# A graph network on one core: the logit rows through a padded tile and a DRAM scratch instead of eight broadcast transposes

**Profile.** How to read it: one execution, slowest core, us unless ns; L and a number is a source line. 1 busy time by engine, 2 the same in 40 slices (tenths; PEclk the granted TensorE clock), 3 DMA queues, 4 the chain that set the end, 5 groups by cost and what they waited for, 6 DMA issues and landing times.

```text
span 678.1 us, 14796 instructions
## 1 busy us (share of the span) xinstructions
PE 660.4 (97%) x4820; PEld 626.1 (92%) x4820; DVE 441.3 (65%) x1354; ACT 343.2 (51%) x816; POOL 390.3 (58%) x443
## 2 busy tenths in 40 slices
PE   8999999999999999999999999999999999999991
PEld 8899989999899988999899998999989999899980
DVE  4736765767647677477665676666765767646476
ACT  5924583346734376263852638425583346713343
POOL 4895678417863288534875257832678417834303
PEclk9999999999999999999999999999999999999996
DMA  8528217253262613526153361625517244322332
GB/s 309 173 89 286 62 43 251 89 172 132 95 217 77 231 63 124 186 77 233 61 170 139 108 237 50 199 95 161 202 41 258 86 158 138 93 93 88 101 115 72
DMA packets 59434, 94.46 MB, mean 139 GB/s; under 512 B 5392, under 2 KB 21904, under 8 KB 59408
## 3 DMA queue, kind: packets, MB, share of 16 engines
q1 hardware_dynamic: 58992, 93.87, 41.7%
q10 hardware_dynamic: 416, 0.27, 0.1%
HBM read 85.72 MB, written 8.39 MB: 139 GB/s over the span
## 4 chain that ended last, share of the span: by engine, by line
PE 95%; ACT 2%; DVE 1%; DMA 1%; issue 1%; POOL 0%; SPq 0%; DVEq 0%; POOLq 0%
PE hop L1001 9%; PE hop L1003 9%; PE hop L1002 9%; PE hop L1080 9%; PE hop L1079 9%; PE hop L1081 8%; PE gen L1001 8%; PE gen L1003 8%; PE gen L1002 7%; PE misc L1001 2%; PE misc L1003 2%; PE misc L1002 2%; PE si_b L1193 2%; PE si_b L1194 2%; PE hop L1193 2%; PE hop L1194 2%
## 5 line engine op out<-in xcount | busy, mean ns | idle before, releaser
L398 POOL TENSOR_TENSOR a_lo<-m_unit,a_hi 128x512 fp32r<-128x512 f32 x128 | 164.0, 1297 | 32.0 <-ACT a_hi L546 20.8
L1001 PE MATMUL hop<-z_cat,a_hi 128*128 128x256 f32 x512 | 144.8, 283 | 0.0
L1003 PE MATMUL hop<-z_cat,a_lo 128*128 128x256 f32 x512 | 144.1, 281 | 0.0
L1002 PE MATMUL hop<-z_cat,a_hi 128*128 128x256 f32 x512 | 144.0, 281 | 0.0
L1080 PE MATMUL hop<-y_cat,a_hi 128*128 128x258 f32 x480 | 136.0, 283 | 0.0
L1079 PE MATMUL hop<-y_cat,a_hi 128*128 128x258 f32 x480 | 135.8, 283 | 0.0
L1081 PE MATMUL hop<-y_cat,a_lo 128*128 128x258 f32 x480 | 134.3, 280 | 0.0
L486 POOL TENSOR_TENSOR xn<-xw,xn 128x256 f32<-128x256 f32 x64 | 47.3, 739 | 95.0 <-ACT xw L650 95.0
L1001 PEld LDWEIGHTS hop<-z_cat,a_hi 128*128 128x128 f32 x512 | 96.4, 188 | 0.0
L1002 PEld LDWEIGHTS hop<-z_cat,a_hi 128*128 128x128 f32 x512 | 96.4, 188 | 0.0
L1003 PEld LDWEIGHTS hop<-z_cat,a_lo 128*128 128x128 f32 x512 | 96.4, 188 | 0.0
(11 more groups left out here) (185 smaller groups left out, 1480.2 us busy)
## 6 DMA issues: line engine op xcount, KB each, us to landing
m_unit<-adjT_dram SPq DMA_DIRECT2D x128, 256.0 KB, 4.9
stage<-adj_dram SPq DMA_DIRECT2D x128, 256.0 KB, 4.3
stage<-xT_dram SPq DMA_DIRECT2D x32, 256.0 KB, 3.8
xn<-x_dram SPq DMA_DIRECT2D x16, 512.0 KB, 4.6
out_dram<-v_sb SPq DMA_DIRECT2D x14, 512.0 KB, 3.3
out_dram<-v_sb SPq DMA_DIRECT2D x3, 256.0 KB, 2.1
xw<-Wk_dram SPq DMA_DIRECT2D x1, 512.0 KB, 6.3
xn<-bk_dram SPq DMA_DIRECT2D x1, 384.0 KB, 8.3
```

The lines of the kernel that those rows point to most:

```text
L398: TT(a_lo[:, jt, cols], m_unit[:, u % MR, :], a_hi[:, jt, cols].bitcast(F32), ALU.subtract)\
L1001: mm(o, l_hi, r_hi, start=first, stop=False)
L1002: mm(o, l_hi, r_lo, start=False, stop=False)
L1003: return mm(o, l_lo, r_hi, start=False, stop=last)
```

**Old kernel.**

| what | before |
|---|---|
| median of 3 runs | 678.93 us |
| the profiled execution | 679.86 us, span 678.1 us |
| granted TensorE clock, share of full | 0.991 |
| TensorE busy | 660.4 us (97%), 4820 matmuls and transposes |
| VectorE busy | 441.3 us (65%) |
| GpSimd busy | 390.3 us (58%) |
| ScalarE busy | 343.2 us (51%) |
| transfers | 94.46 MB, the queue that SP issues to 41.7% of 16 engines' span |
| chain that ended last, by engine | PE 95%, ACT 2%, DVE 1%, DMA 1%, issue 1% |
| all waits of TensorE in the records | 5.9 us, in 7 waits, the longest 2.1 us |

**Computes.**

```python
Xw = X @ Wv + bv
sj = Xw @ aw[:d, 0]
si = Xw @ aw[d:, 0]
e = leaky_relu(sj[:, None, :] + si[:, :, None] + ab[0], 0.2)
alpha_matrix = A * exp(e)
transition = alpha_matrix / (sum(alpha_matrix, axis=-1, keepdims=True) + 1e-12)
for k in range(3):
    H = H + Xk @ Wk[k] + bk[k]
    Xk = einsum('bij,bjd->bid', transition, Xk)
x = layernorm(x + relu(H))
# second layer
scores = einsum('bnd,bmd->bnm', q, k) / 8
w = softmax(sum(scores * adj, axis=-1, keepdims=True), axis=1)
x = layernorm(x + w * v)
```

**Modification.** In the first slot nothing changes but a memset. In the seven slots that have both a front and a back:

- VectorE clears a tile `si_pad` of 128x2x128 once, at the start.
- ScalarE copies the four columns of `factor` of a half into the first four columns of `si_pad`.
- TensorE makes one transpose of `si_pad` a half instead of four: it gives 4 rows of 128 in `si_b`.
- ScalarE copies these 4x128 to `si_four`, SP stores them to a DRAM scratch (2 KB), waits for the store, and loads them back, broadcast to 128 partitions (256 KB), into free columns of `xw`. ScalarE copies those to the whole of `si_b`.
- The alpha units start one tile of hop 2 later; units 12 to 15 come after the normalisation, where 14 and 15 were.
- SP loads units 4 to 7 after the first half's round trip and 8 to 11 after the second's; before it was unit 4, and then 5 to 11.

```diff
@@ -110,6 +110,11 @@
         x1t_lo = z_cat[:, NT // 2:NT, :].rearrange("p a b -> p (a b)").rearrange("p (c n) -> p c n", c=DC)
 
 
+        si_pad = sb("si_pad", [P, NH, P])
+        si_four = sb("si_four", [TPH, NH, P])
+        si_row = [xw[:, 2 * h:2 * h + 2, 0:D] for h in range(NH)]
+        si_dram = nc.dram_tensor("si_dram", (NH, TPH, P), F32, kind="Internal").ap()
+
         hop = [psum(f"hop{i}", [P, 512]) for i in range(2)]
         si_b = [psum(f"si_b{i}", [P, HALF]) for i in range(NH)]
         gen = [psum(f"gen{i}", [P, 512]) for i in range(3)]
@@ -142,7 +147,8 @@
 
 
         LO_AT_HOP2 = ((), (), (), (), (0, 1), (2,), (3,), (4,))
-        M_AT_HOP2 = ((0, 1), (2, 3), (4, 5), (6, 7), (8, 9), (10, 11), (12,), (13,))
+        M_AT_FIRST = ((0, 1), (2, 3), (4, 5), (6, 7), (8, 9), (10, 11), (12,), (13,))
+        M_AT_HOP2 = ((), (0, 1), (2, 3), (4, 5), (6, 7), (8, 9), (10,), (11,))
         XW_AT_FIRST = (0, 1, 2, 4, 6, 8, 9, 10)
         LO_LEFT = sum(len(us) for us in LO_AT_HOP2)
 
...
@@ -312,6 +324,14 @@
                              adj[g].rearrange("(n p) j -> p n j", p=P)[:, it, h * HALF:(h + 1) * HALF])\
                     .then_inc(s_adjs[v % SR], 16)
 
+            def spread_si(f, h):
+
+                sp.wait_ge(si_four_kept, nth(f - 1, NH, h + 1))
+                sp.dma_start(si_dram[h], si_four[:, h, :]).then_inc(s_si_out[h], 16)
+                sp.wait_ge(s_si_out[h], nth(f - 1, 16, 16))
+                sp.dma_start(si_row[h], si_dram[h:h + 1].rearrange("o (a n) p -> o a (n p)", a=2).to_broadcast([P, 2, D]))\
+                    .then_inc(s_si_in[h], 16)
+
             def load_weights(group, sem_):
                 for dst, src in group:
                     sp.dma_start(dst, src).then_inc(sem_, 16)
@@ -356,9 +376,14 @@
                         sp.dma_start(xn[:, tiles, :],
                                      x[g].rearrange("(n p) d -> p n d", p=P)[:, tiles, :]).then_inc(s_xn[h], 16)
                     if front and h == 0:
-                        load_adj_a(f, XC)
+                        if back:
+                            spread_si(f, 0)
+                        for u in range(XC, 8):
+                            load_adj_a(f, u)
                 if front:
-                    for u in range(XC + 1, MR):
+                    if back:
+                        spread_si(f, 1)
+                    for u in range(8, MR):
                         load_adj_a(f, u)
                     if not has_prior(f):
                         load_weights(((wqk_raw, WqkT), (wvT_raw, WvT)), s_par_rest)
@@ -527,16 +552,34 @@
                 nc.scalar.copy(wqk_hi[:, :, :], wqk_raw)
                 nc.scalar.copy(wv_hi[:, :, :], wvT_raw).then_inc(s_wqkv_hi, 1)
 
-            def y_hi_tile(f, nt):
+            def y_hi_tile(f, back, nt):
 
                 act.wait_ge(logit_done, nth(f, NT, nt + 1))
                 nc.scalar.activation(factor[:, nt, :], logit[:, nt, :], ACT.Exp).then_inc(factor_done, 1)
                 act.wait_ge(factor_done, nth(f, NT, nt + 1))
+                if back and nt % TPH == TPH - 1:
+                    pad_si(f, nt // TPH)
                 nc.scalar.mul(y_cat[:, nt, 0:D], bank(U_XW2 + nt)[:, 0:D], factor[:, nt, 1:2])\
                     .then_inc(y_hi_done, 1)
 
             def g_hi_columns(f):
                 nc.scalar.copy(y_cat[:, :, D:YL], factor[:, :, 1:2].to_broadcast([P, NT, 2])).then_inc(g_hi_done, 1)
+
+            def pad_si(f, h):
+
+                if h == 0:
+                    act.wait_ge(s_si_pad, 1)
+                nc.scalar.copy(si_pad[:, h, 0:TPH], factor[:, h * TPH:(h + 1) * TPH, 2]).then_inc(si_pad_done, 1)
+
+            def keep_si(f, h):
+
+                act.wait_ge(si_four_done, nth(f - 1, NH, h + 1))
+                nc.scalar.copy(si_four[:, h, :], si_b[h][0:TPH, 0:P]).then_inc(si_four_kept, 1)
+
+            def si_copy(f, h):
+
+                act.wait_ge(s_si_in[h], nth(f - 1, 16, 16))
+                nc.scalar.copy(si_b[h][:, :].rearrange("p (a b) -> p a b", a=2), si_row[h]).then_inc(si_done, 1)
 
             def a_hi_unit(f, g, back, u):
                 h, jt = divmod(u, NT)
@@ -627,7 +670,9 @@
                             normalise_out(t, n)
                 if front:
                     for nt in range(NT):
-                        y_hi_tile(f, nt)
+                        y_hi_tile(f, back, nt)
+                        if back and nt == 5:
+                            keep_si(f, 0)
                         if not back and nt in (1, 4):
                             w10_hi_copy(nt // 4)
                     g_hi_columns(f)
@@ -651,6 +696,11 @@
                     if tail and it == 0:
                         normalise_out(t, NT - 1)
                     if front:
+                        if it == 0:
+                            keep_si(f, 1)
+                            si_copy(f, 0)
+                        if it == 3:
+                            si_copy(f, 1)
                         for u in LO_AT_HOP2[it]:
                             a_hi_unit(f, g, back, u)
                     if it == 5:
@@ -741,6 +791,8 @@
                 last = V.tensor_scalar(c_add[:, k:k + 1], c_psum, COEF[k], None, ALU.mult)
             step(last)
 
+            V.memset(si_pad[:, :, :], 0.0).then_inc(s_si_pad, 1)
+
             def logit_tile(f, nt):
                 dve.wait_ge(xw2_done, nth(f, NT, nt + 1))
                 V.tensor_tensor(logit[:, nt, :], bank(U_XW2 + nt)[:, D:D + LC], c_add[:, :], ALU.add)\
@@ -938,7 +990,7 @@
                             dve.wait_ge(stats_done, nth(g, NT, TPH))
                             moments(g, 0, aggr_done, var_done)
                     if front:
-                        for u in M_AT_HOP2[it]:
+                        for u in (M_AT_HOP2 if back else M_AT_FIRST)[it]:
                             alpha_unit(f, u)
                 if front and not back:
                     alpha_unit(f, 14)
@@ -961,8 +1013,8 @@
                     x1t_lo_part(g, front, 1)
                     for n in range(TPH, NT):
                         normalise_x1(g, front, n)
-                    alpha_unit(f, 14)
-                    alpha_unit(f, 15)
+                    for u in range(12, UNITS):
+                        alpha_unit(f, u)
                     qk_lo_part(g, front, 0)
                     x1t_lo_part(g, front, 2)
                     x1t_lo_part(g, front, 3)
@@ -1041,13 +1093,19 @@
                                w2_hi[:, c, :], w2_lo[:, c, :], c == 0, c == DC - 1)
                 last.then_inc(xw2_done, 1)
 
-            def si_rows(f, h):
-
-                pe.wait_ge(factor_done, nth(f, NT, (h + 1) * TPH))
-                if h == 0 and has_prior(f):
+            def si_four_rows(f, h):
+
+                pe.wait_ge(si_pad_done, nth(f - 1, NH, h + 1))
+                if h == 0:
+                    pe.wait_ge(z_lo_done, nth(f - 1, NT, TPH))
                     pe.wait_ge(m_done, nth(f - 1, UNITS, UNITS))
                     if has_prior(f - 1):
                         pe.wait_ge(w_part_done, nth(f - 2, SU, SU))
+                nc.tensor.transpose(si_b[h][:, 0:P], si_pad[:, h, :], ident[:, :]).then_inc(si_four_done, 1)
+
+            def si_rows(f, h):
+
+                pe.wait_ge(factor_done, nth(f, NT, (h + 1) * TPH))
                 for n in range(TPH):
                     last = nc.tensor.transpose(si_b[h][:, n * P:(n + 1) * P],
                                                factor[:, h * TPH + n, 2:3].to_broadcast([P, P]), ident[:, :])
@@ -1220,7 +1278,7 @@
                 if front:
                     for nt in range(NT):
                         if back and nt == NT - 2:
-                            si_rows(f, 0)
+                            si_four_rows(f, 0)
                         xw2_tile(f, tail, nt)
                     if not back:
                         si_rows(f, 0)
@@ -1232,7 +1290,7 @@
                             x1_transpose(g, front, 1)
                         hop2_tile(g, it)
                         if front and it == 0:
-                            si_rows(f, 1)
+                            si_four_rows(f, 1)
 
                 if front and not back:
                     for nt in range(NT):
```

More of the change, by code:

```diff
@@ L161, in bass_gnn_pair @@
         s_adjs = [sem(f"s_adjs{i}") for i in range(SR)]
+        s_si_out = [sem(f"s_si_out{i}") for i in range(NH)]
+        s_si_in = [sem(f"s_si_in{i}") for i in range(NH)]
+        s_si_pad = sem("s_si_pad")
+        si_pad_done = sem("si_pad_done")
+        si_four_done = sem("si_four_done")
+        si_four_kept = sem("si_four_kept")
         s_xn = [sem(f"s_xn{i}") for i in range(NH)]
```

**Effect.** Run time went down by 0.62%.

The changed kernel takes 674.86 us (median of 6 runs, 674.26 to 677.02) where the kernel before takes 679.07 us (6 runs). The ratio is 0.9938, 95% interval 0.9928 to 0.9948: faster by 4.2 us.

A forecast was written before the change was run, and what follows sets the result against it. The prediction took TensorE to bound the kernel: removed transposes save 4.2 us (3.7 to 4.6), while added copies and the DRAM round trip cost little or nothing. It forecast 674.7 us, range 673.7 to 677.4.

The forecast's parts named there:

- the sum: TensorE, 14 halves: three of four transposes removed, 0.26 to 0.33 us a half, 3.7 to 4.6 us in all, taken as 4.2.
- TensorE as the only bound: Where the change acts, TensorE is busy 97% of the span, so work removed comes off the time unless a wait appears.
- a group's 0.44 us: TensorE's four transposes of one half: the next matmul would have started at 299.64 without them, instead of 300.08.
- the cost of changing over: TensorE, around a half's transposes: what is left of 0.44 us beyond the four's 0.35, which one transpose may still pay.
- the prediction's bracket: TensorE's saving a half: three quarters of 0.35 or of 0.44 us, so 0.26 to 0.33 us.
- The round trip: DRAM store and load: half 0's rows in SBUF near 305.5 to 308.5, units want them at 308.48, VectorE waits little.
- half 1 has longer: Second half's DRAM store and load: more time than half 0 has before its units want the rows; no size given.
- Units 12 to 15 in a row: They hold up the split of q and k by 1.4 us; TensorE comes about 2 us after it is ready now.
- The way to the other side: Slow transfers block ScalarE, units come 3 us late, TensorE waits 1.5 us a slot: 685 us; chance of slower 0.08.

**Why the prediction was right.**

**The main cause is TensorE's time for the 42 transposes that went.** The prediction put the sum at 4.2 us, from 0.26 to 0.33 us a half in 14 halves, and the time at 674.7 us. The change measured 674.86 us against 679.07 us. Two runs show that this is the cause. With three of four transposes left out of the kernel before and nothing else changed, which leaves three quarters of `si_b` stale, it took 675.32 us. With the whole change in place but its one transpose made four times it took 679.52 us, ratio 1.0006 to the kernel before. In the timelines TensorE's stretch of `xw2` falls by 0.31 to 0.32 us and hop 2 by 0.32 us in each of seven slots, together 4.4 us, and no other stretch behind the first hop 1 changes by more than 0.04 us.

**TensorE as the only bound held.** Its recorded waits were 5.9 us before and 5.7 us after, and it carries 95% of the chain in both. Work taken from it came off the time in full: 4.4 us in the slots, 3.5 to 4.9 us by the interval of the times.

**One reading inside the sum was wrong, with little effect.** The prediction took 0.35 us of a group's 0.44 us as the four transposes, 0.09 each, and the rest as the cost of changing over that a lone transpose might still pay. The trace of the change shows a lone transpose to cost 0.12 us in all; three fewer save 0.31 to 0.32 us, about 0.11 each, and a separate cost of changing over is at most 0.01 us. What misled is the first matmul behind a transpose: its record starts 0.02 us after the lone transpose's and is 0.37 us long instead of 0.28, which is best read as a start drawn too early. The step shows in the matmul after it. So the upper end of the prediction's bracket, 0.33 us a half, was nearer than the 0.30 us that it took, and its 4.2 us equals the measured 4.2 us to a tenth partly by luck. The recorded duration of a transpose, 271 ns, is not what it takes from the stream, because matmuls overlap. The Trainium skill, page "TensorE: Matmul & The Clock Gate", section "Part 4: PE-mode transpose", gives about 275 ns for a 128x128 bf16 transpose in one kernel's context, most of it access latency; this trace has about that duration for fp32, beside the step of 0.11 to 0.12 us.

**The round trip was hidden, with single terms missed.** The prediction had half 0's rows in SBUF at 305.5 to 308.5 us, from a store of 2.1 us and a load of 2.1 to 4.9 us, on the clock of the kernel before. In the changed kernel the 2 KB store held SP 1.2 us, the load landed 3.4 us after its issue (median of all 3.5 us), at 305.8 us on that clock, and the rows stood in PSUM 1.6 us before their first unit. It gave VectorE over a microsecond to spare in a tile of hop 2; the timeline before shows 1.5 us in the first tiles and 0.7 us in most later ones, which was still enough. It also said that half 1 has longer. Its rows were indeed ready 2.5 us before their first unit, but its store held SP for 4.8 us behind four unit loads, an output store and a load of x, and ScalarE stood 2.4 us for them, some 0.6 us short of where such a wait begins to cost. The prediction looked there at the units on VectorE, and not at ScalarE's own work behind the wait. The Trainium skill, page "DMA: Bandwidth & Descriptors", section "Queues, rings and completion order", says that each DMA engine consumes the descriptors of a ring in ring order; the 4.8 us against 1.2 us for the same store agree with that.

**The new places of the units are not what paid.** With the alpha units back at their old places, and the round trip kept, the kernel took 676.1 us, ratio 0.9943 (0.9926 to 0.9960), an interval that holds the change's 0.9938. VectorE then waits 2.3 us a slot for the rows, and hop 2 on TensorE stays at 22.90 us. So the wait that the prediction wanted to be small on VectorE could be 2.3 us without cost. Units 12 to 15 in a row fitted as it said: no wait of TensorE appeared there.

**The way to the other side was real, and its condition was put in the wrong place.** The prediction gave 685 us if both transfers took 4.9 us or more, ScalarE stood blocked, units came 3 us late and TensorE waited 1.5 us a slot, 10 us in all. In half 1 of the slot followed the trip did take 9.3 us, 4.8 for the store and 4.5 for the load, and cost nothing. With the broadcast load made twice in half 0 the kernel took 686.7 us, in half 1 684.1 us, and in both 711.1 us. What decides is neither half 0 nor VectorE's wait for its first units. It is ScalarE, which stands in order before half 1's rows and so holds up the relu, residual and statistics of hop 2's later tiles and the normalisation of the first four; TensorE pays at the transposes and the q and k products after hop 2. In the slots of all these runs the loss is how far ScalarE's copy of half 1 starts past 15.6 us after the start of hop 2, but for two slots of the last run where a lower clock adds 0.8 us. In the changed kernel it starts at 12.6 to 15.1 us, so the tightest slot has 0.5 us in hand.

**What to carry to other kernels.**

Where TensorE hardly waits, read the cost of an instruction from the starts of its neighbours, as far as the second matmul behind it, and multiply by the count. A latency of several microseconds elsewhere can replace that work for nothing if it fits. Check what an in-order engine holds up while it stands for a transfer, and not only when the consumer of the data wants it: here a wait of 2.3 us on VectorE cost nothing, while ScalarE standing 3.7 to 5.4 us a slot for half 1 cost 9 to 12 us in seven slots. Find how late the data may come before anything is lost: two delays that each cost 12 and 9 us cost 36 us together, because the room ahead of that point is there only once. A small store that a round trip depends on waits behind the large transfers issued before it (4.8 us against 1.2 us); no run here moved it, and in this kernel the longer wait was hidden.

**What the runs showed of the hardware.**

- The same 2 KB store from SBUF to DRAM held its issuer 1.2 us in a quiet queue and 4.8 us behind some 2 MB of transfers (4.3 to 5.6 us in the seven slots). A load of 256 KB broadcast from 2 KB of DRAM landed in 3.1 to 4.7 us, as other loads of 256 KB do.
- A transpose of 128x128 fp32 takes 0.11 to 0.12 us of TensorE's stream at the full clock, whether its operand is a broadcast column or a tile.
- TensorE's granted clock fell to 0.50 to 0.62 in stretches of 4 us in two of the seven slots of the run with both second loads, after TensorE had stood 2.6 us; in another slot of that run it had stood 3.1 us and the clock stayed at 1.00. The two slots lost some 0.8 us more.
